# Four blocks of the first sequence transposed by DMA instead of TensorE, with a new order around them

### What does this kernel compute?

```python
def layer(x):                                   # x: (16, 2048, 1024) f32
    xn = (x - x.mean(-1)) / sqrt(x.var(-1) + 1e-5)
    q, k, v = xn @ w_q, xn @ w_k, xn @ w_v      # head of 128
    A = softmax(q @ k.T / sqrt(128))
    s = ((A @ v) * head_dim_mask) @ w_o         # (2048, 1024)
    w = int4_quantized(kernel)                  # clip(round(kernel / scale)) * scale, scale = max|kernel| / 7
    g = silu(xn @ w + bias + (xn @ a) @ b)      # a: (1024, 16), b: (16, 1024)
    return x + s * g
```

### What was edited?

Blocks 12 to 15 are no longer turned by TensorE. ScalarE normalizes each and writes the high part by rows (`x_high`), GpSimd writes the low part by rows (`x_low`), and the SyncE queue turns both by DMA (`x_transposes`), with the load of block b+4 behind each. Row parts lie in four places now (`parts`): in `xio`, in `G[1]`, and in `xin[4]` and `xin[5]`. The statistics of blocks 12 and 13 are inverted one by one, and `inverse(14)` stands behind their low parts. TensorE's two scale matmuls and half of V (`v_and_xa(3, 0, ...)`) now come before the Q projection of the fourth group. VectorE and ScalarE are ordered to match.

```diff
+DMAT = 12
...
+    parts_at = [nc.lookup_mloc(t).addr for t in (xio_t, G[1], xin[4], xin[5])]
...
-    INVERSE = [(4, 1), (5, 1)] + [(b, 2) for b in range(6, 30, 2)] + [(30, 1), (31, 1)]
+    INVERSE = [(4, 1), (5, 1), (6, 2), (8, 2), (10, 2), (12, 1), (13, 1)] + [(b, 2) for b in range(14, 30, 2)] + [
+        (30, 1), (31, 1)]
...
     def wait_xT(e, b):
-        if b < NTB:
+        if b < DMAT:
             e.wait_ge(v_xl, b + 1)
+        elif b < NTB:
+            e.wait_ge(t_y[parts(b)], 32 * ((b - DMAT) // 4 + 1))
         else:
             e.wait_ge(t_x[b % 2], 32 * ((b - NTB) // 2 + 1))
+    def parts(b):
+        return (b - DMAT) % 4 if b < NTB else 2 + b % 2
+    def part_no(b):
+        return b - DMAT + 1
...
     def load_beside(e, b):
-        if b < NTB + 4:
-            e.wait_ge(p_tx, b - 3)
-        else:
-            e.wait_ge(g_xl, b - NTB - 3)
+        e.wait_ge(g_xl, part_no(b - 4))
...
         def x_transposes(b):                      # SyncE
-            e.wait_ge(g_xl, b - NTB + 1)
-            e.wait_ge(p_f, 2 * (b - NTB) + 2)
-            e.dma_start_transpose(xT_of(xTh, b), xh[b % 2][:, :]).then_inc(t_x[b % 2], 16)
-            e.dma_start_transpose(xT_of(xTl, b), xl[b % 2][:, :]).then_inc(t_x[b % 2], 16)
+            e.wait_ge(g_xl, part_no(b))
+            if b >= NTB:
+                e.wait_ge(p_f, 2 * (b - NTB) + 2)
+            done = t_x[b % 2] if b >= NTB else t_y[parts(b)]
+            e.dma_start_transpose(xT_of(xTh, b), xh[parts(b)][:, :]).then_inc(done, 16)
+            e.dma_start_transpose(xT_of(xTl, b), xl[parts(b)][:, :]).then_inc(done, 16)
...
-        for b in range(NTB, NTB + 4):
-            load_beside(e, b)
+        for b in range(12, NTB):
+            x_transposes(b)
+            load_beside(e, b + 4)
...
         q_proj(2)                                 # TensorE
-        x_transposes(12)
-        x_transposes(13)
         for i in range(2):
             for j in range(2):
                 v_and_xa(2, i, j)
-        x_transposes(14)
-        x_transposes(15)
         k_proj(2)
         xa_transposes(2)
         e.wait_ge(v_kmax, 1)
-        e.wait_ge(v_xl, 15)
+        e.wait_ge(v_xl, DMAT)
         e.matmul(PS[0:1, 0:128], kmaxc[:, :], identf[:, :], start=True, stop=True,
                  is_transpose=True).then_inc(p_kt, 1)
-        q_proj(3)
+        v_and_xa(3, 0, 0)
+        v_and_xa(3, 0, 1)
         e.wait_ge(v_sc, 1)
         e.wait_ge(v_ones, 1)
         e.matmul(PS[:, 0:3], onesr[0:1, :], ksc[0:1, 0:3], start=True,
                  stop=True).then_inc(p_kb, 1)
-        for i in range(2):
-            for j in range(2):
-                v_and_xa(3, i, j)
+        q_proj(3)
+        v_and_xa(3, 1, 0)
+        v_and_xa(3, 1, 1)
         k_proj(3)
...
         q_low(2)                                  # VectorE, behind kernel_max(1)
-        x_low(12)
-        x_low(13)
         kernel_max(2)
         va_low(2, 0)
+        kernel_max(3)
         va_low(2, 1)
-        x_low(14)
-        x_low(15)
-        kernel_max(3)
...
         xT_high(11)                               # ScalarE
-        normalize(12)
-        normalize(13)
+        x_high(12)
+        x_high(13)
         k_high(1)
         e.dma_start(b_st[:, :], lbst_hbm[:, :]).then_inc(ld_b, 16)
+        x_high(14)
+        x_high(15)
         q_high(2)
-        xT_high(12)
-        xT_high(13)
-        normalize(14)
-        normalize(15)
         va_high(2, 0)
         va_high(2, 1)
-        xT_high(14)
-        xT_high(15)
         k_high(2)
...
-        for b in range(6, NTB, 2):                # GpSimd
-            inverse(b)
+        inverse(6)
+        inverse(8)
+        inverse(10)
+        inverse(12)
+        inverse(13)
+        x_low(12)
+        x_low(13)
+        inverse(14)
+        x_low(14)
+        x_low(15)
```

More of the change, by code:

```diff
@@ L93, in build_nc @@
     xin = [sb(f"xin{i}", [128, D], F32) for i in range(6)]
[L94 to L97, removed]
     xTh = sb("xTh", [128, NKC * S], BF16); xTl = sb("xTl", [128, NKC * S], BF16)
@@ L127, in build_nc @@
     b_st = tanh_sb
+    parts_at = [nc.lookup_mloc(t).addr for t in (xio_t, G[1], xin[4], xin[5])]
+    xh = [nc.alloc_sbuf_tensor_at(f"xh{i}", [128, D], BF16, offset=at)
+          for i, at in enumerate(parts_at)]
+    xl = [nc.alloc_sbuf_tensor_at(f"xl{i}", [128, D], BF16, offset=at + 2048)
+          for i, at in enumerate(parts_at)]
     PS = ctx.enter_context(nc.psum_tensor("PS", [128, 2048], F32))
@@ L140, in build_nc @@
     ld_mask, ld_b = sem("ld_mask"), sem("ld_b")
+    t_y = [sem(f"t_y{i}") for i in range(4)]
     t_x = [sem(f"t_x{i}") for i in range(2)]
@@ L272, in res_load @@
                 e.wait_ge(p_kb, 1)
+                e.wait_ge(t_y[0], 32)
             if b >= 2:
@@ L372, in q_proj @@
             wait_xT(e, 4 * g + 3)
+            if 4 * g >= DMAT - 2 and g < NG:
+                wait_xT(e, 4 * g)
+                wait_xT(e, 4 * g + 1)
             if g < NG:
@@ L402, in v_and_xa @@
                         e.wait_ge(v_xt, g)
-            if g <= 1:
+            if g <= 1 or (g < NG and (b - 4 * g) // 2 == 0):
                 wait_xT(e, b)
@@ L433, in scores @@
                     e.wait_ge(v_kl, (b // NTB) * NG + j + 1)
[L434 to L437, removed]
+                    if b == 0 and j == 0:
+                        e.wait_ge(v_xl, DMAT)
+                        e.wait_ge(v_is, 1)
                 else:
@@ L793, in vector_program @@
         e.tensor_scalar(ksc[0:1, 2:3], ksc[0:1, 1:2], 0.5, None, Alu.mult).then_inc(v_sc, 1)
+        va_low(3, 0)
         e.wait_ge(p_kb, 1)
         e.tensor_copy(invsc[:, :], PS[:, 0:3]).then_inc(v_is, 1)
-        q_low(3)
         e.wait_ge(v_is, 1)
         stacked_b()
-        va_low(3, 0)
+        q_low(3)
         va_low(3, 1)
@@ L867, in x_high @@
             e.wait_ge(a_xn, b)
-            if b >= NTB + 2:
+            if b == DMAT:
+                e.wait_ge(g_val, 1)
+            elif b == DMAT + 1:
+                e.wait_ge(g_wkl, 1)
+            elif b == DMAT + 2:
+                e.wait_ge(p_tx, 11)
+            elif b == DMAT + 3:
+                e.wait_ge(p_tx, 12)
+            elif b < NTB + 2:
+                e.wait_ge(t_y[parts(b)], 32)
+            else:
                 e.wait_ge(t_x[b % 2], 32 * ((b - NTB) // 2))
-            e.copy(xh[b % 2][:, :], x_row(b)[:, :]).then_inc(a_xh, 1)
+            e.copy(xh[parts(b)][:, :], x_row(b)[:, :]).then_inc(a_xh, 1)
         def q_high(g):
@@ L997, in scalar_program @@
         xT_high(11)
-        normalize(12)
-        normalize(13)
+        x_high(12)
+        x_high(13)
         k_high(1)
         e.dma_start(b_st[:, :], lbst_hbm[:, :]).then_inc(ld_b, 16)
+        x_high(14)
+        x_high(15)
         q_high(2)
-        xT_high(12)
-        xT_high(13)
-        normalize(14)
-        normalize(15)
         va_high(2, 0)
         va_high(2, 1)
-        xT_high(14)
-        xT_high(15)
         k_high(2)
+        va_high(3, 0)
+        kernel_whole(0)
+        kernel_whole(1)
         q_high(3)
[L1013 to L1016, removed]
+        for c in range(2, 5):
             kernel_whole(c)
         va_high(3, 1)
-        for c in range(4, 7):
+        for c in range(5, 7):
             kernel_whole(c)
@@ L1083, in x_low @@
         def x_low(b):
-            e.wait_ge(a_xh, b - NTB + 1)
-            e.tensor_tensor(xl[b % 2][:, :], x_row(b)[:, :], xh[b % 2][:, :],
+            e.wait_ge(a_xh, part_no(b))
+            e.tensor_tensor(xl[parts(b)][:, :], x_row(b)[:, :], xh[parts(b)][:, :],
                             Alu.subtract).then_inc(g_xl, 1)
@@ L1120, in gpsimd_program @@
         e.memset(mhalf[:, :], -0.5).then_inc(g_half, 1)
+        offset(1)
         e.wait_ge(ld_va, 16)
@@ L1124, in gpsimd_program @@
         e.tensor_tensor(va_l[:, :], va_st, va_h[:, :], Alu.subtract).then_inc(g_val, 1)
-        offset(1)
         e.wait_ge(ld_wq, 16)
```

### What does the profiler show before the change?

The page is one execution under the profiler, slowest core; times in us unless marked ns, Lnnn a source line. Parts: engine busy times, 40 slices in busy tenths (PEclk is TensorE's granted clock), DMA queues, the critical chain, the costliest instruction groups (busy, mean ns, idle before and its releaser), DMA issues.

```text
span 621.5 us, 13000 instructions; the slowest of 8 cores (616.9 to 621.5 us)
## 1 busy us (share of the span) xinstructions
PE 596.8 (96%) x4563; PEld 358.1 (58%) x4563; DVE 382.2 (61%) x606; ACT 280.9 (45%) x435; POOL 176.1 (28%) x209
## 2 busy tenths in 40 slices
PE   1799999999999999999999999999999999999996
PEld 1797656465555555565557666455555565555563
DVE  2687956766767677666754411466566665666564
ACT  2566526655355465553554521334443433334440
POOL 1732307133322434243244820001221111111203
PEclk9999999999999999999999999999999999999999
DMA  7894320569989999999897760185657767775566
GB/s 222 277 317 138 102 69 2 114 150 192 215 188 195 236 172 236 193 191 220 184 211 193 157 82 1 27 172 143 136 136 169 156 153 160 153 162 137 136 153 186
DMA packets 184430, 99.99 MB, mean 161 GB/s; under 512 B 170800, under 2 KB 170800, under 8 KB 183856
## 3 DMA queue, kind: packets, MB, share of 16 engines
q1 hardware_dynamic: 182064, 91.58, 65.5%
q10 hardware_dynamic: 2304, 7.60, 4.4%
HBM read 40.44 MB, written 16.78 MB: 92 GB/s over the span
## 4 chain that ended last, share of the span: by engine, by line
PE 95%; DMA 2%; DVE 1%; issue 0%; POOL 0%; ACT 0%; SPq 0%; DVEq 0%; ACTq 0%; POOLq 0%
PE W L461 18%; PE W L460 18%; PE W L482 4%; PE W L484 4%; PE W L483 4%; PE PS L441 4%; PE PS L442 4%; PE PS L440 4%; PE W L408 3%; PE W L409 3%; PE W L410 3%; PE PS L345 2%; PE W L353 2%; PE W L357 2%; PE W L355 2%; PE PS L353 2%
## 5 line engine op out<-in xcount | busy, mean ns | idle before, releaser
L460 PE MATMUL W<-q_sb,xTh 128*128 128x512 bf16 x512 | 194.0, 379 | 0.0
L461 PE MATMUL W<-q_sb,xTl 128*128 128x512 bf16 x512 | 194.0, 379 | 0.0
L1107 POOL TENSOR_TENSOR xio<-G,xio 128x1024 f32<-128x1024 f32 x31 | 73.1, 2357 | 304.4 <-DVE G L661 288.0
L935 ACT ACTIVATE A_sb<-PS,nmax 128x1024 f32<-128x1024 f32 x64 | 70.7, 1111 | 127.0 <-DVE nmax L688 127.0
L700 DVE TENSOR_TENSOR Al<-A_sb,Ah 128x1024 bf16<-128x1024 f32 x64 | 83.9, 1349 | 55.4 <-ACT Ah L911 55.4
L685 DVE TENSOR_REDUCE nm<-PS 128x1 f32<-128x1024 f32 x64 | 78.0, 1223 | 19.0 <-PE PS L442 17.1
L460 PEld LDWEIGHTS W<-q_sb,xTh 128*128 128x128 bf16 x512 | 50.1, 98 | 60.3
L461 PEld LDWEIGHTS W<-q_sb,xTl 128*128 128x128 bf16 x512 | 50.1, 98 | 60.3
L484 PE MATMUL W<-ATl,Vh 128*128 128x128 bf16 x496 | 84.7, 219 | 0.0
L483 PE MATMUL W<-ATh,Vl 128*128 128x128 bf16 x496 | 84.7, 219 | 0.0
L482 PE MATMUL W<-ATh,Vh 128*128 128x128 bf16 x496 | 84.7, 219 | 0.0
(11 more groups left out here) (147 smaller groups left out, 952.7 us busy)
## 6 DMA issues: line engine op xcount, KB each, us to landing
xio<-x SPq DMA_DIRECT2D x32, 512.0 KB, 4.2
y<-xio SPq DMA_DIRECT2D x31, 512.0 KB, 3.1
xin<-x SPq DMA_DIRECT2D x20, 512.0 KB, 5.6
xin<-x ACTq DMA_DIRECT2D x12, 512.0 KB, 4.4
arena<-kern SPq DMA_DIRECT2D x4, 1024.0 KB, 9.5
ATh<-Ah SPq DMA_TRANSPOSE x64, 3.8
ATl<-Al SPq DMA_TRANSPOSE x64, 3.7
xio<-va SPq DMA_DIRECT2D x1, 576.0 KB, 12.2
```

Source lines behind the costliest of these rows:

```text
L460: e.matmul(ps, xT_chunk(xTh, c, b), mv_, start=c == 0, stop=False)
L461: e.matmul(ps, xT_chunk(xTl, c, b), mv_, start=False, stop=False)
L935: e.activation(A_sb[:, h * 1024:(h + 1) * 1024], PS[:, h * 1024:(h + 1) * 1024], Act.Exp, bias=nmax[:, i:i + 1], scale=1.0, accum_out=asum ...
L1107: e.tensor_tensor(xio[b % 2], G[b % 2][:, :], xio[b % 2], Alu.add).then_inc(g_out, 1)
```

### What were the times without the change?

| what | value |
|---|---|
| time, median of 3 runs (range) | 621.35 us (620.43 to 741.68) |
| the profiled execution: its own time | 623.12 us |
| its span in the trace, slowest core (all cores) | 621.5 us (616.9 to 621.5) |
| PE busy | 596.8 us, 96% |
| VectorE, ScalarE, GpSimd busy | 61%, 45%, 28% |
| chain that ended last, TensorE's share | 95% |
| granted TensorE clock, all slices | 9 (90% or more) |

### What was predicted before the run?

TensorE was taken to bound the stretch from 60 to 122 us. About 3.7 us removed less some 1.5 us of new waits left about 2 us gained: 619.3 us predicted, range 617.0 to 621.9.

### Did it help?

The kernel needs nearly the same time, 0.44% more.

The changed kernel takes 623.70 us (median of 5 runs, 622.28 to 624.62) against 621.34 us before; the ratio is 1.0044, with an interval of 1.0028 to 1.0060. It is slower by about 2.4 us. Executions in which one die ran at a lower clock, such as the 741.68 us in the table of before, are left out of every ratio and mean here. The profiled execution took 623.58 us, its span is 621.7 us on core 0, and the eight cores lie between 618.4 and 621.7 us.

What follows compares the result with a forecast made beforehand.

Steps and rivals of the forecast that it cites:

- four blocks of TensorE transposes removed, about 3.7 us: Between 60 and 122 us, TensorE drops 32 transposing matmuls; two blocks take 1.91 us, so four save about 3.7 us.
- a new wait of 1 to 3 us: Third group's small transposes: last low part comes near 84 to 86 us, TensorE is there near 83, so it waits.
- the 2 us of the sum: From 60 to 122 us: 3.7 us taken off TensorE less some 1.5 us given back, about 2 us gained.
- block 15's DMA transposes are about even with TensorE: Fourth group: block 15's transposes land at 85.5 to 89.5 us, and its Q starts near 88 us, so about even.
- The strongest way to the other side: Block 14's normalization and DMA landings come late, TensorE waits over 4 us in two places, time about 622.5 us.

### Why was the prediction wrong?

The prediction was 619.3 us, a gain of about 2 us; the kernel became slower by 2.4 us.

**The main cause is the start of the kernel, which the prediction put at nothing.** It summed the stretch from 60 to 122 us and took what lies ahead of it as unchanged, without a reason. But the diff also moves one small GpSimd operation, the offset of block 1, ahead of the split of the V weights. On core 0 TensorE then runs dry for 2.74 us near 18 us, and goes on at half the granted clock (0.50); the eight 128x128 transposes of block 2 took 1.94 us instead of 1.04. The half clock lasts 3.4 to 6.8 us on the eight cores. On core 0 all 3.40 us of the loss are there by the first Q product, and 2.7 of them arise while the matmuls are slow. With this line alone moved in the kernel before, the time went from 621.39 to 624.06 us, ratio 1.0039 (1.0026 to 1.0052); the whole change has 1.0044. The Trainium skill, "TensorE: Matmul & The Clock Gate", Part 1, says that the array's clock is gated to half when TensorE has been idle and comes back with activity; the trace agrees, with 0.50 behind the idle 2.74 us and 1.00 on the same core when the line was put back.

Put back alone in the changed kernel, the line took only 0.5 us off the time (623.70 to 623.16 us), although the mean core then took 617.85 us, 0.5 less than in the kernel before. The time is that of the slowest of eight cores, and single cores were then late for the reason given below. With that reason out of the way, start and end together were worth 3.5 us (622.69 us with both as changed, 619.16 with both put right).

**The step "four blocks of TensorE transposes removed, about 3.7 us" was right, and so was "a new wait of 1 to 3 us".** The prediction followed the later inversion of block 14 through the Q copy on ScalarE to the low parts on VectorE, and put 1.5 us on it. The wait measured 1.5 us on every core. From the second group's K projection to the first scores the kernel before takes 42.76 us, and the changed one, with the loads moved behind the transposes, 40.70: the gain of 2.06 us is the 2 us of the sum, and with the wait of 1.5 us it makes 3.6 us removed.

**The step "block 15's DMA transposes are about even with TensorE" failed: it had no term for the queue, and it was taken for one core.** The prediction added two issues of 1.23 us and a landing of about 6 us to the end of low part 15, 79 to 81 us. That makes 87.5 to 89.5 us; the lower end that it gave, 85.5, would need a landing of 4 us. Low part 15 was ready at 78.95 us on core 0, as forecast. But the block's first transpose was issued 3.2 us after that, since the second issue for block 14 took 3.43 us and a load of 512 KB stood between, and the second issue for block 15 took 2.35 us. The landings on that core, 4.6 to 5.9 us, were not longer than the 6 us. TensorE was there near 87.4 us and waited 2.6; on the other seven cores it waited 0.2 us at most. In the changed kernel with a mended end, two cores waited 3.0 and 3.1 us, and both then got half the clock. About even on most cores is late on some, and the time is that of the slowest. With start and end put right and the loads left in place, the mean core was 1.3 us faster than before and the slowest was not (622.04 us, ratio 1.0005). With the loads behind the transposes as well, the time was 619.16 us, ratio 0.9969 (0.9957 to 0.9981).

**A term of 0.8 us at the end was missing.** The change lengthens GpSimd's program by 23 recorded instructions, and a code load of 8 KB moved from behind the end of the kernel (1.1 us behind it on core 0) into its last stores (2.4 us ahead of the end), which then landed later on all eight cores: the last stretch took 0.8 us more on average. Twelve more GpSimd instructions, which do nothing, moved the load to 587.3 us on core 0: no code load stood in the last 6 us, and the last stretch went from 229.5 to 228.7 us on seven of eight cores. That the load is GpSimd's is read from this and from the counts of instructions, not from a name in the trace. The Trainium skill, "Runtime: NRT & Kernel Launch", Instruction fetch mechanics, says that an engine's sequencer loads its code by DMA while it runs, at a cost mostly hidden; here this one was not hidden.

The strongest way to the other side that the prediction named, a late normalization of block 14 and late DMA landings, with waits of over 4 us in two places and some 622.5 us, was part of what happened, but the smaller part. The parts add up roughly: a gain of 2.1 us, against 1.8 to 2.7 for the start, 0.8 for the end and 1 to 2 for the slowest core in the fourth group. The last is the loosest: moving the loads gained 1.0 us with start and end as changed (623.70 to 622.69, with overlapping intervals) and 2.2 us in ratio with both put right (1.0005 to 0.9969).

### What carries over to other kernels?

Read every line of a diff, not the part that its name tells of: a step moved on an idle-looking engine at the start can leave TensorE dry, and here most of the loss came behind the idle stretch, at half the granted clock. Where the metric is the slowest of eight cores, a transfer that is on time on average is late; what is needed soonest on a queue goes ahead of loads that are needed later. When a gain is lost, split the span at marks that all cores share and compare core by core: here the stretch that was changed showed its 2 us, and the loss stood elsewhere.

### What did the runs show of the hardware that was not expected?

- An idle stretch of 2.74 us, in a start where TensorE had worked only in pieces, was followed by a granted clock of 0.50. In the changed kernel with twelve waits added on GpSimd, idle stretches of 1.83 and 1.62 us near 20 us left two cores at 1.00, and one of 1.80 us was followed by 0.50 on a third. In the fourth group of that kernel waits of 3.0 and 3.1 us behind a long busy stretch were followed by 0.50, while a wait of 2.6 us in the changed kernel left the clock at 1.00.
- A granted clock of 1.00 near the start probably means that the records have no entry yet: with the one line moved in the kernel before, core 2 shows 1.00 from 22 to 26 us, where eight transposes took the 1.94 us that they take at 0.50 (1.04 at 1.00).
- A code load of 8 KB among the last stores went with a landing of these 256 KB stores in 2.7 to 3.1 us over the eight cores, 2.1 to 2.3 without it, and where it falls moved with the number of GpSimd instructions.
- Issuing the two DMA transposes of block 14 or 15 took 2.6 to 3.2 us on the eight cores with the loads behind all transposes, start and end put right, and 2.9 to 4.7 us in the changed kernel, where 512 KB loads stood between the blocks.
- In the profiled executions the attention of the first sequence took 288.79 us, to 10 ns, on every core of every kernel here.
